# Lower 16-bit parts of projected q and k by a product with minus the identity in PSUM and a ScalarE copy, with new order tables

**Trace summary.** How to read it: one execution, slowest core, us unless ns; L and a number is a source line. 1 busy time by engine, 2 the same in 40 slices (tenths; PEclk the granted TensorE clock), 3 DMA queues, 4 the chain that set the end, 5 groups by cost and what they waited for, 6 DMA issues and landing times.

```text
span 122.8 us, 3062 instructions; the slowest of 8 cores (119.8 to 122.8 us)
## 1 busy us (share of the span) xinstructions
PE 109.7 (89%) x1142; PEld 68.2 (55%) x1149; DVE 92.9 (76%) x211; ACT 67.5 (55%) x146; POOL 46.5 (38%) x57
## 2 busy tenths in 40 slices
PE   6989997725989979999999999999999999799991
PEld 2475553511246634555656656666654676589890
DVE  0886988963999999978998879998961558556631
ACT  1243149102425879868496666917695887612330
POOL 2451443001999579997170000396000019220000
PEclk9999999995589999999999999999999999999999
DMA  3697233379934505230631000000000000000101
GB/s 104 166 345 251 85 105 95 86 121 253 244 98 162 196 27 189 94 108 6 206 124 59 1 0 5 5 1 5 1 1 6 0 8 0 0 5 0 45 0 43
DMA packets 9041, 9.99 MB, mean 81 GB/s; under 512 B 1153, under 2 KB 7585, under 8 KB 9025
## 3 DMA queue, kind: packets, MB, share of 16 engines
q1 hardware_dynamic: 8114, 9.10, 24.6%
q10 hardware_dynamic: 912, 0.69, 2.0%
HBM read 3.61 MB, written 0.26 MB: 32 GB/s over the span
## 4 chain that ended last, share of the span: by engine, by line
PE 74%; ACT 8%; SPq 5%; DMA 3%; issue 3%; DVE 3%; POOL 1%; DVEq 0%; ACTq 0%; POOLq 0%
PE bank L892 13%; PE bank L872 12%; PE bank L824 9%; PE bank L968 6%; PE bank L782 4%; PE bank L702 4%; PE bank L716 3%; ACT probs L1089 3%; DMA in_parts<-qk_parts 3%; PE bank L837 3%; PE bank L994 3%; SPq L519 3%; PE bank L813 3%; SPq L514 2%; PE bank L869 2%
## 5 line engine op out<-in xcount | busy, mean ns | idle before, releaser
L1259 DVE TENSOR_REDUCE partial<-bank 128x1 f32<-128x512 f32 (+2 forms) x72 | 45.3, 685 | 6.7 <-PE bank L824 5.9
L1089 ACT ACTIVATE probs<-bank 128x512 f32<-128x512 f32 (+2 forms) x80 | 39.7, 561 | 14.3 <-PE bank L872 14.0
L872 PE MATMUL bank<-qs_all,ks_all 97*128 97x256 f16 (+3 forms) x192 | 26.6, 246 | 0.3
L824 PE MATMUL bank<-ks_all,qs_all 96*128 96x256 f16 (+1 forms) x64 | 19.3, 351 | 3.3 <-DVE partial L1259 2.0
L872 PEld LDWEIGHTS bank<-qs_all,ks_all 97*128 97x128 f16 x192 | 14.7, 97 | 7.2 <-ACT probs L1089 1.7
L892 PE MATMUL bank<-probs,vg 128*9 128x256 f32 (+3 forms) x384 | 18.6, 327 | 0.0
L617 POOL TENSOR_TENSOR rstd<-rstd,power 128x2 f32<-128x2 f32 x6 | 4.3, 709 | 25.2 <-DVE rstd L1143 25.1
L651 POOL TENSOR_TENSOR rope<-rope 128x512 f32<-128x512 f32 x9 | 11.4, 1269 | 2.8 <-DVE rope L1192 1.5
L892 PEld LDWEIGHTS bank<-probs,vg 128*9 128x9 f32 x384 | 8.1, 90 | 7.7 <-issue 2.5
L824 PEld LDWEIGHTS bank<-ks_all,qs_all 96*128 96x128 f16 x64 | 5.9, 99 | 9.1 <-DVE partial L1259 3.1
L782 PE MATMUL bank<-in_parts,lat_w 128*128 128x512 f16 x18 | 8.2, 461 | 2.3 <-DMA in_parts<-qk_parts 2.3
(11 more groups left out here) (127 smaller groups left out, 172.7 us busy)
## 6 DMA issues: line engine op xcount, KB each, us to landing
ks_all<-klat_hi SPq DMA_DIRECT2D x14, 128.0 KB, 2.3
in_parts<-qk_parts SPq DMA_DIRECT2D x6, 192.0 KB, 4.0
cos_sin<-in_cos_sin SPq DMA_DIRECT2D x2, 512.0 KB, 5.8
ks_all<-klat_lo SPq DMA_DIRECT2D x8, 128.0 KB, 2.3
qs_all<-qlat_hi SPq DMA_DIRECT2D x6, 128.0 KB, 2.3
pack_bits<-in_bits SPq DMA_DIRECT2D x1, 448.0 KB, 4.0
x_keys<-in_x_keys SPq DMA_DIRECT2D x3, 128.0 KB, 3.6
qs_all<-qlat_lo SPq DMA_DIRECT2D x3, 128.0 KB, 2.3
```

What stands on the lines that cost most here:

```text
L824: last = nc.tensor.matmul(job[:, h * w:(h + 1) * w], qs[g][0:PARTS, h0 + h, i * P:(i + 1) * P], ks[g][0:PARTS, h0 + h, k0:k0 + w], start=T ...
L872: last = nc.tensor.matmul(to[:, h, :], ks[g][0:SHIFT_ROW + 1, e * heads + h, j * P:(j + 1) * P], qs[g][0:SHIFT_ROW + 1, e * heads + h, q0: ...
L1089: nc.scalar.activation(probs[unit % RING][:, e * heads:(e + 1) * heads, 0:n], bank[S_BANKS[m % len(S_BANKS)]][:, 0:heads * n].rearrange("p ...
L1259: nc.vector.tensor_reduce(partial[:, g, h0:h0 + heads, half, slot:slot + 1].rearrange("p h o -> p (h o)"), job[:, 0:heads * w].rearrange(" ...
```

**Old kernel.**

| | us |
|---|---|
| runs | 125.11, 125.76, 135.66 (median 125.76) |
| profiled execution | 124.67 |
| its span (slowest core; all 119.8 to 122.8) | 122.8 |
| PE / DVE / ACT / POOL busy | 109.7 / 92.9 / 67.5 / 46.5 |
| granted clock of the cores | 0.972 to 1.000 |

**Reference program.**

```python
# x: 4 x 1024 x 128, 16 heads of 8, latent width 32
h = layernorm(x)
q, k, v = split(h @ c_attn_w.T + c_attn_b)            # into heads
q_lat, k_lat, v_lat = q @ q2l_w.T + q2l_b, k @ kv2l_w.T + kv2l_b, v @ kv2l_w.T + kv2l_b
q_lat, k_lat = rope(q_lat), rope(k_lat)
att = softmax(causal((q_lat @ wqk_w.T + wqk_b) @ k_lat.T / sqrt(32)))
x = x + heads_joined((att @ v_lat) @ l2o_w.T + l2o_b) @ cproj_w.T + cproj_b
h = layernorm(x); h = concat(h, -h)
h = 2 * relu(s0 * h @ (+-1: 256 x 512))
h = 2 * relu(s1 * h @ (+-1: 512 x 512))
x = x + s2 * h @ (+-1: 512 x 128)
```

**Patch.** The lower part is no longer computed on VectorE (k) and GpSimd (q). A new step D multiplies the upper part by minus the identity into the same PSUM bank, and ScalarE copies what is left, with the bias, to float16. The other edits: the MLP's second hidden layer is kept in two float16 parts instead of float32, with the scale moved behind the last layer and its sign into w1; the shift row of an item is one DMA instead of two, behind two transposes instead of one; all normalising is on VectorE; one product of the rope of group 0's q is on GpSimd; the loads of late weights are a step of their own; the clearing of the warm-up tile is in ten pieces, and its products are float32; and all order tables have new values, with a table NUDGE that moves single steps.

```diff
-ITEMS = [(0, 0), (0, 1), (1, 1), (2, 1), (3, 1), (1, 0), (2, 0), (3, 0)]
+ITEMS = [(0, 0), (0, 1), (1, 1), (2, 1), (3, 1), (1, 0), (3, 0), (2, 0)]
-J_AT = (-8.206, -6.767)
-WARM_AT = ((-11.351, 2), (-5.263, 2), (-5.209, 0), (-4.993, 0))
-GATHER_AT = -7.552
+J_AT = (-8.199, -6.425)
+WARM_AT = ((-11.56, 0), (-5.658, 0), (-4.716, 0), (-3.042, 6))
+GATHER_AT = -3.212
 ...
-KLO_ON_DVE = ((0, 0), (0, 1), (3, 0))
-MASK_ON_DVE = (4, 5)
-WARM_UP = (14, 0, 1)
-NORM_ON_ACT = (6, 7)
+KLO_ON_DVE = ((0, 1),)
+MASK_ON_DVE = (4,)
+WARM_UP = (14, 0, 4)
+WARM_COLS = 1024
+CLEARED = 10
+NORM_ON_ACT = ()
+LOADS_AT = -3.677
+NUDGE = {('E', 7): -0.232, ('S', 4, 6, 0): -0.527, ('B', 0, 1, 2): 1.015,
...
+SHIFT_ON_ACT = ((2, 0),)
+FIRST_ON_POOL = (('q', 0, 0),)
+PARTS_ON_PE = True
+D_AT = (-7.278, -6.274)
 # gpsimd
+            if PARTS_ON_PE or Q_LO_ON_PE:
+                nc.gpsimd.tensor_scalar(minus_eye[:, :], ident[:, :], -1.0, None, ALU.mult).then_inc(eye_set, 1)
-                elif step[0] == "J":
+                elif step[0] == "J" and not PARTS_ON_PE:
                     nc.gpsimd.tensor_tensor(qk_parts[:, 1, q_cols[n]], q_whole[n], qk_parts[:, 0, q_cols[n]],
 # tensor
+                elif what == "D" and PARTS_ON_PE:
+                    n = step[1]
+                    pe.wait_ge(eye_set, 1)
+                    pe.wait_ge(k_hi_part, n + 1)
+                    nc.tensor.matmul(bank[K_BANK[n]][:, :], minus_eye[:, :], qk_parts[:, 0, k_cols[n]], start=False, stop=True,
+                                     skip_group_check=True).then_inc(k_left, 1)
+                    pe.wait_ge(q_hi_part, n + 1)
+                    nc.tensor.matmul(bank[Q_BANK[n]][:, 0:HALF], minus_eye[:, :], qk_parts[:, 0, q_cols[n]], start=False, stop=True,
+                                     skip_group_check=True).then_inc(q_left, 1)
-                    nc.tensor.transpose(job[0:HG * TPH, 0:P], row_max[g][half][:, :], ident[:, :]).then_inc(job_filled, 1)
+                    for t in range(TPH):
+                        last = nc.tensor.transpose(job[0:HG, t * P:(t + 1) * P], row_max[g][half][:, t * HG:(t + 1) * HG], ident[:, :])
+                    last.then_inc(job_filled, 1)
 # tensor, last layer
-                                last = nc.tensor.matmul(bank[L2_BANKS[m][t]][:, t * P:(t + 1) * P], h2[:, f, t * P:(t + 1) * P], w2[:, f, :],
+                            for part, kept in ((h2_hi, h2_hi_kept), (h2_lo, h2_lo_kept)):
+                                for t in range(TPH):
+                                    last = nc.tensor.matmul(bank[L2_BANKS[m][t]][:, t * P:(t + 1) * P], part[:, f, t * P:(t + 1) * P], w2[:, f, :],
 # scalar
-                    nc.scalar.activation(qk_parts[:, 0, q_cols[n]], source, ACT.Identity, bias=b_qkv[:, 0:1])
-                    nc.scalar.activation(q_whole[n], source, ACT.Identity, bias=b_qkv[:, 0:1]).then_inc(q_kept, 1)
+                    nc.scalar.activation(qk_parts[:, 0, q_cols[n]], source, ACT.Identity, bias=b_qkv[:, 0:1]).then_inc(q_hi_part, 1)
+                elif what == "D" and PARTS_ON_PE:
+                    act.wait_ge(k_left, n + 1)
+                    nc.scalar.activation(qk_parts[:, 1, k_cols[n]], bank[K_BANK[n]][:, :], ACT.Identity, bias=b_qkv[:, 1:2]).then_inc(k_lo_part, 1)
+                    act.wait_ge(q_left, n + 1)
+                    nc.scalar.activation(qk_parts[:, 1, q_cols[n]], bank[Q_BANK[n]][:, 0:HALF], ACT.Identity, bias=b_qkv[:, 0:1]).then_inc(q_lo_part, 1)
 # vector
-            nc.vector.memset(warm[:, :], 0.0).then_inc(warm_set, 1)
+            for n in range(CLEARED):
+                nc.vector.memset(warm[:, part], 0.0).then_inc(warm_set, 1)
-                elif what == "J":
+                elif what == "J" and not PARTS_ON_PE:
                     nc.vector.scalar_tensor_tensor(out=qk_parts[:, 1, k_cols[n]], in0=bank[K_BANK[n]][:, :], scalar=b_qkv[:, 1:2],
+                        for group, source in zip(GROUPS[m], L1_BANKS[m]):
+                            dve.wait_ge(h2_hi_kept, groups_done(m, group[0]))
+                            nc.vector.scalar_tensor_tensor(out=features(h2_lo, group), in0=bank[source][:, 0:len(group) * HALF], scalar=0.0,
+                                                           in1=features(h2_hi, group), op0=ALU.max, op1=ALU.subtract).then_inc(h2_lo_kept, 1)
```

More of the change, by code:

```diff
@@ L184, in schedule @@
     at += [(when, ("J", n)) for n, when in enumerate(J_AT)] + [(when, ("U", n)) for n, when in enumerate(U_AT)]
-    at += [(LAT_AT, ("Z",)), (GATHER_AT, ("G",))]
+    at += [(max(when, J_AT[n]), ("D", n)) for n, when in enumerate(D_AT)]
+    at += [(LAT_AT, ("Z",)), (GATHER_AT, ("G",)), (max(LOADS_AT, GATHER_AT), ("N",))]
     at += [(when, ("H", n)) for n, (when, _) in enumerate(WARM_AT)]
@@ L210, in schedule @@
     at += [(when, ("X", 0, s)) for when, s in zip(TAIL_AT, MLP_STEPS)]
-    steps = [step for _, step in sorted(at, key=lambda x: x[0])]
+    at.sort(key=lambda x: x[0])
+    chains = {}
+    for when, step in at:
+        what = step[0]
+        chain = (("B",) + step[1:3] if what in "BR" else ("L", step[1]) if what in "LK" and step[1] > 0 else "V" if what in "VY" else
+                 (what, step[1]) if what == "X" else what if what in "SEUFA" else step)
+        chains.setdefault(chain, []).append((when + NUDGE.get(step, 0), step))
+    ordered = []
+    for chain in chains.values():
+        ordered.extend(zip(sorted(when for when, _ in chain), (step for _, step in chain)))
+    steps = [step for _, step in sorted(ordered, key=lambda x: x[0])]
     for g in range(1, NG):
@@ L221 @@
 STEPS = schedule()
-COS_FIRST, SIN_FIRST = ({step[1:3]: n for n, step in enumerate(s for s in STEPS if s[0] == "A" and s[3] == kind)} for kind in range(2))
+COS_FIRST, SIN_FIRST = ({step[1:3]: n for n, step in enumerate(s for s in STEPS if s[0] == "A" and s[3] == kind and s[1:] not in FIRST_ON_POOL)}
+                        for kind in range(2))
+FIRST_POOL = {step[1:]: n for n, step in enumerate(s for s in STEPS if s[0] == "A" and s[1:] in FIRST_ON_POOL)}
 def numbered(kinds):
@@ L279 @@
 HALVES_DONE = (1, 0)
+SCALES = 6
 TURN_BANKS = (JOB_BANKS[:2], S_BANKS[:2])
@@ L361, in build @@
         row_max = [[sb(f"row_max{g}{half}", [P, HG * TPH]) for half in range(2)] for g in range(NG)]
-        max_t = [[sb(f"max_t{g}{half}", [HG * TPH, P], F16) for half in range(2)] for g in range(NG)]
+        max_t = [[sb(f"max_t{g}{half}", [HG, HALF], F16) for half in range(2)] for g in range(NG)]
         probs = [sb(f"probs{r}", [P, HG, HALF]) for r in range(RING)]
@@ L380, in build @@
         h1_hi, h1_lo = (x_keys[:, n * FC:(n + 1) * FC, :].bitcast(F16) for n in range(2))
-        h2 = xh_all[:, :, :].rearrange("p (f u) c -> p f (u c)", f=FC)
+        h2_hi, h2_lo = (xh_all[:, n * FC:(n + 1) * FC, :].bitcast(F16) for n in range(2))
         q_whole = [rope[0][1][1][:, n * HALF:(n + 1) * HALF] for n in range(CHUNKS)]
@@ L407, in build @@
         lat_ready0, first_cos, first_sin = (sem(n) for n in ("lat_ready0", "first_cos", "first_sin"))
+        first_evac, first_pool, eye_set = (sem(n) for n in ("first_evac", "first_pool", "eye_set"))
+        q_hi_part, k_left, q_left, w_left = (sem(n) for n in ("q_hi_part", "k_left", "q_left", "w_left"))
         job_filled = sem("job_filled")
@@ L432, in build @@
             "xn_hi_kept", "xn_lo_kept", "l0_ready", "h1_hi_kept", "h1_lo_kept"))
-        l1_ready, h2_act, h2_dve, l2_ready, out_made = (sem(n) for n in (
-            "l1_ready", "h2_act", "h2_dve", "l2_ready", "out_made"))
+        l1_ready, h2_hi_kept, h2_lo_kept, l2_ready, out_made = (sem(n) for n in (
+            "l1_ready", "h2_hi_kept", "h2_lo_kept", "l2_ready", "out_made"))
         out_stored = [sem(f"out_stored{n}") for n in range(1 + TPH)]
@@ L470, in wait_stacks, with first_made, first_read, q_read @@
                 eng.wait_ge(k_stacked[g][chunk], STACK)
-        first_use = {JOB_BANKS[0]: (first_b_kept, 1), JOB_BANKS[1]: (first_sin, 1 + SIN_FIRST[("k", 1)]),
-                     JOB_BANKS[2]: (first_sin, 1 + SIN_FIRST[("k", 0)]), JOB_BANKS[3]: (k_lo_part, 1)}
+        def first_made(operand, n, kind):
+            if (operand, n, kind) in FIRST_POOL:
+                return first_pool, FIRST_POOL[(operand, n, kind)] + 1
+            return (first_cos, first_sin)[kind], (COS_FIRST, SIN_FIRST)[kind][(operand, n)] + 1
+        def first_read(operand, n, kind):
+            if (operand, n, kind) in FIRST_POOL:
+                return first_evac, FIRST_POOL[(operand, n, kind)] + 1
+            return first_made(operand, n, kind)
+        def q_read(n):
+            return (q_lo_part if PARTS_ON_PE else q_kept), n + 1
+        first_use = {JOB_BANKS[0]: (first_b_kept, 1), JOB_BANKS[1]: first_read("k", 1, 1),
+                     JOB_BANKS[2]: first_read("k", 0, 1), JOB_BANKS[3]: (k_lo_part, 1)}
         def tile_normed(m):
@@ L519, in stack_q, with gather, stack_shift @@
```

(108 more changed lines are left out.)

135 lines of the change are left out of this document (74 added, 61 removed), and 5 rows, old and new, of the table NUDGE.

**Forecast.** TensorE was taken as the limit from 50 to 104 us, a relay of VectorE, ScalarE, SyncE's queue and the gather before. Terms 0.8 + 0.5 + 0.9 + 0.3 - 0.8 = 1.7, plus 0.3, gave 2.0 us less: 123.7 us, 121.7 to 125.7.

**Effect.** The kernel now needs 0.77% more time.

The kernel after takes 126.19 us (median of 20 runs, 125.86 to 138.47) against 125.15 us of the kernel before (20 runs): the ratio is 1.0077, with a 95% interval of 1.0055 to 1.010. It is slower by 1.0 us (0.8%), where 2.0 us less, 123.7 us, were forecast. The ratios compare only fast runs: in the slow ones, such as that of 138.47 us, some cores ran at a clock of about 0.83. Its profiled execution took 125.90 us, with a span of 123.9 us.

A forecast was written before the change was run, and what follows sets the result against it.

The forecast's parts named there:

- relay: Stretch ahead of 50 us, said to be limited in turn by VectorE, ScalarE, SyncE's queue and the gather of the parts.
- The stores of group 0: Before the gather: said to hold its issue until 24.26 us, parts long made, so TensorE's 2.30 us wait for it stays.
- the relief of VectorE: Ahead of the gather: k's two lower parts, 0.75 us each, leave VectorE, bringing the row maxima forward, 0.8 us gained.
- the way to the other side: Before the gather: TensorE waits for ScalarE's upper parts, stores, gather and row maxima move back, ending at 126.5 us; slower 0.09.
- The warm-up products between the two halves' maxima: Six products ahead of TensorE's half-clock stretch at 30 to 35 us: 0.5 us gained if they hold the clock.
- A full VectorE: From 30 to 35 us: VectorE is 4.97 us busy, so holding TensorE's clock gives little, 0.5 us.
- The tail: Last layer in two 16-bit parts: 1.6 us less, minus 0.4 and some 0.3 us for making parts, net 0.9 us.
- 0.8 us more of TensorE in the full stretch: From 50 to 104 us: 0.4 us for one more item's masks and 0.4 us for eight more transposes.
- the 0.3 us for fewer stores: Item starts: one store less for each shift, worth 0.4 us at most, entered in the sum as 0.3 us.
- the 0.3 us for reordered steps: Order of steps, no place given: some 0.3 us gained, added to the 1.7 us of the other terms.

**Why the prediction was wrong.**

The main cause of the slowdown is the longer relay ahead of the first attention scores, and two edits made it. Undoing only the lower parts by minus the identity brought the kernel from 1.0077 to 0.9987 of the time before, undoing only the move of group 0's first q product of the rope to GpSimd brought it to 0.9971, and undoing both to 0.993. So they cost 1.8 us together. The rest of the change is worth 0.9 us, and that comes from the clock and not from faster work.

In what follows, core 5 is the core whose clock was whole in the traces of both kernels.

- **The stores of group 0 were said to hold the gather back, so that it stays where it is, and the relief of VectorE to bring the row maxima forward by 0.8 us.** This is the step that failed. A busy share of 4.81 of 5 us was taken for the limit, but VectorE was busy because its input came early. The relay ran through ScalarE's and TensorE's queues too. The change put two copies for each chunk (0.69 and 0.47 us) into ScalarE's and took out one of 0.48 us, and the second chunk's projection now stands behind the first chunk's new step in TensorE's. On core 5 the first row maximum came 2.79 us later, not 0.8 us earlier, and VectorE stood idle for 2.14 us just ahead of it. Of the 2.79 us, 2.19 are the relay, counted from the first product of real data, and 0.60 are a later start. The gather came 2.53 us later, as it now waits for the last lower part (made at 24.18 us) and not for the last store (out of the queue at 23.36 us). That all parts are made long before the stores end was read on one core, the slowest of the kernel before; on core 5 the two ended together, at 21.60 and 21.61 us. With the parts put back alone, the maximum came 0.96 us earlier again.
- **The move of a rope product to GpSimd had no term at all.** It is one short line of the diff among the tables, and it costs as much as what the title names: VectorE waits 1.45 us for it, and its add behind the wait takes 1.36 us instead of 0.52, next to a GpSimd instruction. With it put back alone the kernel took 124.85 us.
- **That TensorE waits in the new steps for ScalarE's upper parts and the stores and the gather move back, to 126.5 us,** was named as the way to the other side, and it came about, at 126.19 us. Its weight, not its mechanism, was wrong. The sum counted work taken off VectorE and left out the same work where it arrived. That the time lies so near is in part luck, as the rope product and the clock were not in it.
- **The warm-up products between the two halves' maxima, 0.5 us.** The size came out, the reasoning only in part. Added alone to the kernel before they gave 0.43%, 0.5 us; taken out of the kernel after they cost 0.7% (1.0145 against 1.0077, with a wide interval). Before, the granted clock fell to 0.5 (1.2 GHz) on six of eight cores for 3.4 or 6.8 us, at 28 to 30 us. On core 0 TensorE had been busy for 0.92 of the 3 us ahead of the fall. With the six products none fell there in the trace, and without them in the new order six fell again. A full VectorE was said to make the clock worth little there. But core 0, whose real work started within 0.06 us of core 5's, took 3.0 us longer with a clock of 0.972, and the slowest core is the one that counts.
- **The tail, 0.9 us net.** The sign was right, the size not: 0.35 us on core 5. The products of the last layer in two 16-bit parts take 1.81 us of the chain instead of 3.37, as forecast; what they need ahead of them was put too low, at 0.7 us, and took 1.2 by the difference. In the first half the ScalarE copy of 0.61 us and the VectorE pass of 0.70 us now stand open between the layers, so from the end of layer 1 to the next layer 1 there are 2.9 us as before. Only the second half gains: 1.68 us from the end of layer 1 to the last sum before, 1.28 us after.
- **0.8 us more of TensorE in the full stretch, for masks and transposes.** Not seen: from the first attention score to the first layer-1 product, core 5 takes 68.2 us before (from 37.26 us) and 67.7 us after (from 41.04 us). What in the new order made up for it was not tried, and neither were the 0.3 us for fewer stores and the 0.3 us for reordered steps.
- **The step from the first row maximum to the first attention score had no term.** It takes 16.4 us before and 17.4 us after on core 5, and 17.4 us also with both relay edits undone. So some other part of the change costs 1.0 us there, which takes back the gains of the full stretch and the tail; which one was not tried.

The balance is, as ratios: both relay edits +1.5%, all the rest -0.7%. Cores with a whole clock show that the rest brings no faster work. Those with a mean clock of at least 0.999 took 120.4 us on average in the kernel before (54 cores of 21 executions), 121.3 us with both relay edits undone (63 of 8) and 123.3 us with the whole change (98 of 18). On core 5, counted from the first product of real data, the kernel before and the one with both undone take the same 114.1 us, and the whole change 116.5 us. What the rest gains is the clock: below 0.99 on 114 of 168 cores before, on 1 of 64 with both relay edits undone and on 1 of 144 with the whole change. In each of the 21 executions of the kernel before, the slowest core was one whose clock had fallen. The six warm-up products are needed for this in the new order (20 of 24 cores fall below 0.99 without them), but they are not enough in the old one (30 of 56 still do with them). What else in the new order keeps the clock up was not tried. The warm-up at the start (float32, cleared in ten pieces) had no term either. It starts real work 0.6 us later on the average core; undone alone it brought nothing that can be measured, 1.0072 against 1.0077. How the new order tables act by themselves was not tried apart.

**What to carry to other kernels.**

Before work is moved off the busiest engine, find the engine that feeds it in that stretch, and add the moved work to the queues that it arrives in: here the two added copies of a chunk, 0.69 and 0.47 us, stood ahead of the next chunk's first link, and the move cost 1.1 us of the kernel's time. A one-line move between engines in a table deserves its own term as much as the edit in the title. On several cores, compare the cores whose clock was undisturbed first: here they lost 2.9 us on average, while the time of the slowest core, whose clock was mended, rose by only 1.0 us.

**What the runs showed of the hardware.**

- A VectorE add of two SBUF operands, 128 x 256 float32, took 0.42 us alone and 1.36 us where a GpSimd `TENSOR_TENSOR` had begun 0.07 us ahead of it; it ended 0.28 us behind that one, on all eight cores of the four traced kernels that had the pair (on core 5 of the kernel after, the add began at 14.90 and the GpSimd instruction at 14.83 us). The Trainium skill, SBUF — State Buffer, section "SBUF: two separate sides", says that such a VectorE instruction and a GpSimd one that reads SBUF take a shared pair of ports by an exclusive lock. By that rule the trace agrees: the add lasted 0.94 us longer than alone.
- The first warm-up products, 14 times 512 bfloat16 columns, took 4.53 to 5.70 us on the eight cores of one execution. Products take 0.43 us at first and 0.21 us later, so the change to the faster pace did not come at the same product on all cores, and the kernel waits for the worst draw: with the whole change, the core that started real work last, at 7.41 us, also had the longest span. Seven float32 products of 256 columns, in 14 records, took 4.94 to 6.03 us in the kernel after. The Trainium skill, TensorE: Matmul & The Clock Gate, in its part 1, says that the number of slow products differs from run to run of one kernel; here it differs between the cores of one execution.
- A drop of the granted clock to 0.5 need not come where it came in the kernel before. With six products added to the kernel before, at 23.3 to 24.4 us on six cores and at 26.5 us on two, none came at 28 to 30 us. But these two cores had had one of 3.41 us at 10 us; they were the two that started real work last, at 7.04 and 7.10 us. In the kernel with the old first warm-up one core had a drop at 17.7 us. What brings those is open.
- The six products do not always prevent the later drop either. With the lower parts put back one core still fell at 29.9 us, and with both relay edits undone one at 28.7 us.
